# Gate biases spread by TensorE instead of broadcast loads, with the prologue's work in another order

## The diff under test

The gate biases are loaded as six rows of 512 (`bias_rows`, three of b_ih and three of b_hh), at the front of SyncE's queue; the four broadcast loads are gone. GpSimd builds `gate_rows`, a 0/1 matrix that picks and adds the rows; four matmuls write the spread biases into the banks of the gates, and ScalarE copies them to SBUF for the later steps. `bias_d` is no longer loaded in four strided loads but as rows and transposed by a small matmul. On ScalarE the copies of the taps come before the load of `tap_blocks`, and the first `xT` before the blocks of `toep_early`; of these it makes two, VectorE six, where it was four and four. `x_row_by_k` moves from ScalarE to VectorE. VectorE makes the low parts of its first nine weight blocks between evictions 3 to 11 of the early convolution, and the others behind all 16.

```diff
+    conv_b_by_k = place("conv_b_by_k", P, parts=KB)
+    bias_rows = place("bias_rows", D, parts=6)
+    gate_rows = place("gate_rows", 4 * P, parts=6)
...
+        FIRST_LOW = 3
+        ON_ACT, ON_DVE = range(0, 2), range(2, C0)
...
@@ sync
             sp.dma_start(x_row[:, :], x[:, 0, :]).then_inc(x_row_loaded, 16)
+            for n, source in enumerate((b_ih, b_hh)):
+                sp.dma_start(bias_rows[3 * n:3 * n + 3, :], source.rearrange("(g n) -> g n", g=3)).then_inc(
+                    bias_rows_loaded, 16)
             for b4 in range(4):
...
             load_weights(0, w_ih)
-            for tile, source in ((bias_rz, b_ih[0:N]), (bias_tmp, b_hh[0:N]),
-                                 (bias_in, b_ih[N:NG]), (bias_hn, b_hh[N:NG])):
-                sp.dma_start(tile[:, :], source.partition_broadcast(P)).then_inc(bias_loaded, 16)
@@ gpsimd
+            nc.gpsimd.tensor_tensor(
+                gate_rows[:, 0:2 * P].rearrange("p (g n) -> p g n", n=P),
+                ident[0:6, 0:2].unsqueeze(2).to_broadcast([6, 2, P]),
+                ident[0:6, 3:5].unsqueeze(2).to_broadcast([6, 2, P]), ALU.add).then_inc(gate_rows_set, 1)
+            nc.gpsimd.tensor_copy(
+                gate_rows[:, 2 * P:4 * P].rearrange("p (g n) -> p g n", n=P),
+                ident[0:6, 2:6:3].unsqueeze(2).to_broadcast([6, 2, P])).then_inc(gate_rows_set, 1)
...
-            pool.wait_ge(bias_loaded, 16 * 4)
-            nc.gpsimd.tensor_tensor(bias_rz[:, :], bias_rz[:, :], bias_tmp[:, :], ALU.add).then_inc(bias_rz_ready, 1)
@@ scalar
+            act.dma_start(conv_b_by_k[:, :].rearrange("k (q r) -> k q r", r=QUAD),
+                          conv_b.rearrange("(q k r) -> k q r", k=KB, r=QUAD)).then_inc(conv_b_by_k_loaded, 16)
+            act.wait_ge(hT_done, 1)
+            act.wait_ge(k_zeroed, 1)
+            nc.scalar.activation(tap_columns(k_full)[:, :, 0:T], tap_columns(ps_hT)[:, :, T:P],
+                                 ACT.Copy).then_inc(k_full_copied, 1)
+            nc.scalar.activation(hT_hi[:, :], ps_hT[:, :], ACT.Copy).then_inc(hT_hi_ready, 1)
             act.wait_ge(tap_pad_stored, 16 * 2)
             act.dma_start(tap_blocks[:, :].rearrange("p (u g) -> p u g", g=G0),
...
-            for q4 in range(QUADS):
-                act.dma_start(bias_d[q4 * QUAD:(q4 + 1) * QUAD, :],
-                              conv_b[q4 * P:(q4 + 1) * P].rearrange("(k r) -> r k", r=QUAD),
-                              allow_slow_non_contiguous=True).then_inc(conv_bias_loaded, 16)
...
+            act.wait_ge(bias_d_done, 1)
+            nc.scalar.activation(bias_d[:, :], conv_bank[0][:, 0:KB], ACT.Copy).then_inc(bias_d_ready, 1)
+            act.wait_ge(bias_d_ready, 1)
+            act.wait_ge(x_row_done, 1)
+            for k in range(KB):
+                nc.scalar.activation(xT[0][:, k * P:(k + 1) * P], ps_x0[:, k * P:(k + 1) * P], ACT.Identity,
+                                     bias=bias_d[:, k:k + 1],
+                                     scale=k_full[:, k * P + T - 1:k * P + T]).then_inc(y0_ready, 1)
             for c in range(2):
                 first = conv_b[c * UNIT:(c + 1) * UNIT]
                 act.dma_start(bias_pair[c * LATE:(c + 1) * LATE, :].rearrange("s (n g) -> s n g", g=UNIT),
...
-            act.wait_ge(x_row_loaded, 16)
-            nc.scalar.activation(x_row_by_k[:, :].rearrange("b (k q r) -> b q k r", k=KB, r=QUAD),
-                                 gate_in_order(x_row), ACT.Copy).then_inc(x_row_by_k_ready, 1)
...
+            for n, (tile, psum) in enumerate(((bias_rz[:, R:R + D], ps_r), (bias_rz[:, Z:Z + D], ps_z),
+                                              (bias_in[:, :], ps_in), (bias_hn[:, :], ps_hn))):
+                act.wait_ge(bias_spread, n + 1)
+                nc.scalar.activation(tile, psum[:, :], ACT.Copy).then_inc(bias_kept, 1)
             act.wait_ge(tap_blocks_loaded, 16)
             act.wait_ge(in_block_set, 1)
-            for c in range(C0 // 2):
+            for c in ON_ACT:
                 nc.scalar.activation(toep_early_block(c), tap_blocks[:, :].rearrange("p (u g) -> p u g", g=G0),
                                      ACT.Identity, scale=in_block[:, c:c + 1]).then_inc(toep_early_ready, 1)
-            act.wait_ge(conv_bias_loaded, 16 * (QUADS + 2))
-            act.wait_ge(x_row_done, 1)
-            for k in range(KB):
-                nc.scalar.activation(xT[0][:, k * P:(k + 1) * P], ps_x0[:, k * P:(k + 1) * P], ACT.Identity,
-                                     bias=bias_d[:, k:k + 1],
-                                     scale=k_full[:, k * P + T - 1:k * P + T]).then_inc(y0_ready, 1)
...
             high_weights(0)
-            act.wait_ge(bias_rz_ready, 1)
-            act.wait_ge(banks_opened, 1)
-            put_bias(ps_r, bias_rz[:, R:R + D], bias_r_put)
-            put_bias(ps_z, bias_rz[:, Z:Z + D], bias_z_put)
-            put_bias(ps_in, bias_in[:, :], bias_in_put)
-            put_bias(ps_hn, bias_hn[:, :], bias_hn_put)
@@ vector
+            dve.wait_ge(x_row_loaded, 16)
+            nc.vector.tensor_copy(in_order(x_row_by_k), gate_in_order(x_row)).then_inc(x_row_by_k_ready, 1)
...
-            for c in range(C0 // 2, C0):
+            for c in ON_DVE:
...
-            for n, (w, k, g) in enumerate(W_PARTS):
-                if n < NB0:
-                    early_evict(n)
-                if not on_pool(w, k, g):
-                    dve.wait_ge(w_hi_ready, n + 1)
-                    low_weights(nc.vector, w, k, g).then_inc(w_lo_ready, 1)
+            def low_part_of_weights(n):
+                dve.wait_ge(w_hi_ready, n + 1)
+                low_weights(nc.vector, *W_PARTS[n]).then_inc(w_lo_ready, 1)
+
+            own = [n for n, part in enumerate(W_PARTS) if not on_pool(*part)]
+            per_matrix = len(own) // 2
+            for n in range(NB0):
+                early_evict(n)
+                if FIRST_LOW <= n < FIRST_LOW + per_matrix:
+                    low_part_of_weights(own[n - FIRST_LOW])
+            for n in own[per_matrix:]:
+                low_part_of_weights(n)
@@ tensor
-            pe.wait_ge(hT_hi_ready, 1)
-            for psum in (ps_r, ps_z, ps_in, ps_hn):
-                mm = nc.tensor.matmul(psum[:, :], hT_hi[:, 0:P], hT_hi[:, :], start=True, stop=True)
-            mm.then_inc(banks_opened, 1)
...
+            pe.wait_ge(conv_b_by_k_loaded, 16)
+            nc.tensor.matmul(conv_bank[0][:, 0:KB], conv_b_by_k[:, :], ident[0:KB, 0:KB], start=True,
+                             stop=True).then_inc(bias_d_done, 1)
+
+            pe.wait_ge(gate_rows_set, 2)
+            pe.wait_ge(bias_rows_loaded, 16 * 2)
+            for n, psum in enumerate((ps_r, ps_z, ps_in, ps_hn)):
+                nc.tensor.matmul(psum[:, :], gate_rows[:, n * P:(n + 1) * P], bias_rows[:, :], start=True,
+                                 stop=True).then_inc(bias_spread, 1)
```

More of the change, by code:

```diff
@@ L146, in conv_residual_gru @@
     lag0_row = place("lag0_row", 8, parts=EARLY)
-    bias_tmp = place("bias_tmp", N)
+    conv_b_by_k = place("conv_b_by_k", P, parts=KB)
+    bias_rows = place("bias_rows", D, parts=6)
+    gate_rows = place("gate_rows", 4 * P, parts=6)
     assert top[0] <= w_at["hh"] + KB * NG * KW
@@ L168, in conv_residual_gru @@
         conv_b_rows_loaded = sem("conv_b_rows_loaded")
+        conv_b_by_k_loaded = sem("conv_b_by_k_loaded")
+        bias_d_done = sem("bias_d_done")
+        bias_d_ready = sem("bias_d_ready")
         bias_early_done = sem("bias_early_done")
@@ L183, in conv_residual_gru @@
         x_early_loaded = sem("x_early_loaded")
-        bias_loaded = sem("bias_loaded")
+        bias_rows_loaded = sem("bias_rows_loaded")
+        gate_rows_set = sem("gate_rows_set")
         conv_bias_loaded = sem("conv_bias_loaded")
-        bias_rz_ready = sem("bias_rz_ready")
         k_full_copied = sem("k_full_copied")
@@ L196, in conv_residual_gru @@
         w_lo_pool_ready = sem("w_lo_pool_ready")
-        banks_opened = sem("banks_opened")
+        bias_spread = sem("bias_spread")
+        bias_kept = sem("bias_kept")
         early_done = sem("early_done")
@@ L489, in _ @@
                           ).then_inc(tap_blocks_loaded, 16)
-            for q4 in range(QUADS):
-                act.dma_start(bias_d[q4 * QUAD:(q4 + 1) * QUAD, :],
-                              conv_b[q4 * P:(q4 + 1) * P].rearrange("(k r) -> r k", r=QUAD),
-                              allow_slow_non_contiguous=True).then_inc(conv_bias_loaded, 16)
+            act.wait_ge(k_full_ready, 1)
+            nc.scalar.activation(k_parts[:, :].rearrange("p (k j l) -> p k j l", l=2, j=P)[:, :, 0:T, 0],
+                                 tap_columns(k_full)[:, :, 0:T], ACT.Copy).then_inc(k_hi_ready, 1)
+            act.wait_ge(bias_early_done, 1)
+            nc.scalar.activation(bias_early[:, :], conv_bank[1][:, 0:G0], ACT.Copy).then_inc(bias_early_ready, 1)
+            act.wait_ge(bias_d_done, 1)
[6 more added lines that the diff above has]
```

(34 more changed lines are left out.)

## The computation

```python
# x: (128, 64, 512)   cond_2048: (128, 512), both the filter taps and the GRU's first state
def conv(x, w, b):          # depthwise, causal, 128 taps, over the 64 time steps
    return conv_general_dilated(x, w, (1,), [(K - 1, 0)], feature_group_count=D) + b

def cell(h, x):
    gi = x @ W_ih + b_ih
    gh = h @ W_hh + b_hh
    i_r, i_z, i_n = split(gi, 3)
    h_r, h_z, h_n = split(gh, 3)
    r = sigmoid(i_r + h_r)
    z = sigmoid(i_z + h_z)
    n = tanh(i_n + r * h_n)
    return (1.0 - z) * n + z * h

x = x + conv(x, cond_2048[:, None, :], L0_cond_b)
out = x + scan(cell, cond_2048, x)      # 64 steps
```

## The kernel as it stood

| | |
|---|---|
| median of 3 runs | 1217.28 us (1215.74 to 1217.77) |
| the profiled execution | 1216.7 us, span 1214.9 us |
| PE busy | 1172.7 us, 97% of the span |
| PEld busy | 974.9 us, 80% |
| DVE busy | 557.7 us, 46% |
| ACT busy | 470.1 us, 39% |
| POOL busy | 17.2 us, 1% |
| TensorE's granted clock, mean | 0.996 |
| DMA, whole span | 93.75 MB, mean 77 GB/s |

### One profiled run, no edit

One profiled execution on the slowest core, in us unless ns is written; L12 is line 12 of the kernel. 1 busy time (PEld: TensorE's weight loads), 2 busy tenths in 40 slices (PEclk: granted clock), 3 DMA queues, 4 the chain that ended last, 5 costly groups with the idle time before them and its releaser, 6 DMA issues.

```text
span 1214.9 us, 14944 instructions
## 1 busy us (share of the span) xinstructions
PE 1172.7 (97%) x5518; PEld 974.9 (80%) x5518; DVE 557.7 (46%) x939; ACT 470.1 (39%) x806; POOL 17.2 (1%) x19
## 2 busy tenths in 40 slices
PE   1998999999999999999999999999999999999997
PEld 1987887878888888888888888888888888888886
DVE  2737777766874333333343333433334334333333
ACT  4526665655663333233332333323333233333232
POOL 0400000000000000000000000000000000000000
PEclk9999999999999999999999999999999999999999
DMA  9988888788752111100111101111011110111100
GB/s 248 298 172 161 162 165 170 172 176 172 162 144 61 27 35 35 35 26 26 35 35 35 27 24 35 35 35 34 19 33 35 35 35 21 30 35 35 35 17 18
DMA packets 253026, 93.75 MB, mean 77 GB/s; under 512 B 177424, under 2 KB 247056, under 8 KB 250944
## 3 DMA queue, kind: packets, MB, share of 16 engines
q1 hardware_dynamic: 248896, 92.09, 32.5%
q10 hardware_dynamic: 4096, 1.22, 0.4%
HBM read 59.12 MB, written 34.14 MB: 77 GB/s over the span
## 4 chain that ended last, share of the span: by engine, by line
PE 92%; SPq 3%; DMA 2%; ACT 1%; DVE 1%; issue 1%; ACTq 0%; DVEq 0%
PE bank L795 83%; PE bank L818 3%; PE bank L757 2%; PE bank L784 2%; PE bank L819 1%; SPq L353 1%; SPq L364 1%; DMA xres<-stage 1%; DMA early<-early_result 1%; ACT toep_early L515 0%; DMA tap_pad<-tap_rows 0%; ACTq L491 0%; DVE stage L694 0%; SPq L338 0%; DMA h<-in_cond_dram 0%
## 5 line engine op out<-in xcount | busy, mean ns | idle before, releaser
L795 PE MATMUL bank<-w_ih_hi,xT_hi 128*128 128x512 f32 x768 | 309.4, 403 | 1.1 <-ACT bank L534 1.1
L795 PE MATMUL bank<-w_hh_hi,hT_hi 128*128 128x512 f32 x768 | 303.8, 396 | 0.0
L795 PE MATMUL bank<-w_ih_hi,xT_lo 128*128 128x512 f32 x768 | 300.8, 392 | 0.0
L795 PE MATMUL bank<-w_ih_lo,xT_hi 128*128 128x512 f32 x768 | 299.9, 391 | 0.0
L795 PE MATMUL bank<-w_hh_hi,hT_lo 128*128 128x512 f32 x768 | 299.9, 390 | 0.0
L795 PE MATMUL bank<-w_hh_lo,hT_hi 128*128 128x512 f32 x768 | 299.7, 390 | 0.0
L795 PEld LDWEIGHTS bank<-w_ih_hi,xT_lo 128*128 128x128 f32 x768 | 144.4, 188 | 31.9
L795 PEld LDWEIGHTS bank<-w_hh_hi,hT_lo 128*128 128x128 f32 x768 | 144.4, 188 | 31.2
L795 PEld LDWEIGHTS bank<-w_hh_lo,hT_hi 128*128 128x128 f32 x768 | 144.7, 188 | 27.9
L795 PEld LDWEIGHTS bank<-w_ih_hi,xT_hi 128*128 128x128 f32 x768 | 144.6, 188 | 27.8 <-ACT bank L534 1.5
L795 PEld LDWEIGHTS bank<-w_hh_hi,hT_hi 128*128 128x128 f32 x768 | 144.4, 188 | 28.0
(11 more groups left out here) (61 smaller groups left out, 884.8 us busy)
## 6 DMA issues: line engine op xcount, KB each, us to landing
x_unit<-in_x_dram SPq DMA_DIRECT2D x64, 256.0 KB, 4.6
out_dram<-outZ SPq DMA_DIRECT2D x256, 64.0 KB, 1.6
toep_ring<-kernel_parts SPq DMA_DIRECT2D x128, 96.0 KB, 3.0
xres<-stage SPq DMA_DIRECT2D x32, 384.0 KB, 4.5
xT<-xres SPq DMA_DIRECT2D x48, 256.0 KB, 2.7
early<-early_result SPq DMA_DIRECT2D x4, 1024.0 KB, 13.6
xT<-early SPq DMA_DIRECT2D x60, 64.0 KB, 2.0
w_ih_raw<-in_L_cond_W_ih_dram SPq DMA_DIRECT2D x12, 256.0 KB, 7.9
```

The costliest lines, as they stand in the source:

```text
L795: mm = nc.tensor.matmul(psum[:, :], a[:, rows], b[w][:, cols], start=False, stop=stop and n == 2, skip_group_check=True)
```

## Timing with the edit

Change in run time: -0.34%.

| | before | after |
|---|---|---|
| median | 1218.2 us (19 runs) | 1214.15 us (1211.89 to 1216.42, 19 runs) |
| ratio | | 0.9966, 95% interval 0.9958 to 0.9973 |
| span of the profiled execution | 1214.9 us | 1211.3 us |

The kernel is 0.34% faster, 4.1 us. The forecast was 1211.0 us, 6.2 us less than before, with a range that ended at 1213.8 us. The forecast started from 1217.28 us, the median of 3 runs; over 19 runs the kernel before took 1218.2 us, and so 0.9 us of the distance between 1211.0 and 1214.15 us belongs to the starting value.

A forecast was written before the change was run, and what follows sets the result against it. TensorE is busy nearly to the end from the first early convolution matmul, so its start was taken to bound the kernel: 1217.3 - 6.2 = 1211.1 us. Predicted 1211.0 us, range 1208.3 to 1213.8.

The forecast's parts named there:

- The starting value: Whole kernel before the change: 1217.3 us, from which the forecast subtracted its gain of 6.2 us.
- When the convolution can start: Prologue: x_early, landing at about 23.0 us, binds instead of ScalarE's blocks; early convolution starts 6.2 us sooner than 29.16 us.
- The matmuls that spread the biases: Prologue on TensorE: four fp32 matmuls, an estimated 4 us, fall in its idle time before 20 us.
- That this shift reaches the end: Early convolution and its store: 28.4 us and 7.08 us move along unchanged, so the 6.2 us are gained.
- That the DMA engines would keep pace: Behind the convolution's start: 1.5 MB of broadcasts less, some 6 us at 250 GB/s, so weights and stores should keep pace.
- The way named for the other side: Early result's store: DMA limits weight loads and stores, it lands as late as before, nothing gained, 1217.5 us; same 0.06.
- That later waits move with it: After the early result's store: later waits, set by loads issued behind that store, move with it; no separate size.

## Afterwards

### Why the prediction was wrong: the DMA engines, not the start of the convolution, set the next step

**The main cause.** The gain comes from the 1.5 MB of broadcast bias loads that are gone, and hardly from the earlier start. SyncE does not issue the loads for the bulk of the convolution before the last store of the early result has landed, and that landing is set by how many bytes the 16 DMA engines have to move before it: the four stores of 1 MB land about 2.4 us apart behind the last load of the weights, which came in at 55.7 us before the change and at 50.2 us after it. Six kernels show it. One has the four broadcast loads back in the place of the six rows. One keeps the whole change and adds the same 1.5 MB of reads, written to DRAM tensors that nobody reads (the broadcast loads wrote to SBUF). One is the kernel before with the bias part of the change alone. One is the changed kernel with the eight blocks of toep_early shared four and four between ScalarE and VectorE again. The landing is where the last store ends in the chain of waits. In the jobs of the unread traffic and of the bias rows alone the kernel before took 1218.6 us, in the others 1218.2 us.

| kernel | 1.5 MB of bias traffic | convolution starts, us | last store takes, us | it lands, us | time, us |
|---|---|---|---|---|---|
| before | yes | 29.16 | 7.08 | 65.4 | 1218.2 |
| changed, broadcast loads back | yes | 23.35 | 13.97 | 66.5 | 1218.74 |
| changed, same traffic unread | yes | 22.04 | 13.23 | 64.5 | 1218.32 |
| before, bias rows alone | no | 28.03 | 3.78 | 60.9 | 1214.86 |
| changed, blocks four and four | no | 25.63 | 5.89 | 60.7 | 1214.04 |
| changed | no | 22.77 | 7.98 | 59.9 | 1214.15 |

Within either group the start moves by 5 to 7 us, the store stretches by most of that, the landing moves by 1 to 2 us, and the time moves by less than 1 us. Between the groups the landing moves by about 5 us and the time by about 4 us.

**Step by step.**

- *The starting value.* The forecast was counted down from 1217.28 us, the median of three runs; nineteen runs gave 1218.2 us. That is 0.9 of the 3.15 us between the forecast of 1211.0 us and the 1214.15 us measured. The forecast's own sum comes to 1211.1 us, and its last line says 1211.0.
- *When the convolution can start.* The forecast said that ScalarE's blocks would no longer be last, that x_early would be, and that the start would move from 29.16 us to 23.0 us. It moved to 22.77 us, and the wait that ended last was x_early. This step held, though narrowly: ScalarE finished its blocks at 22.1 us and not near 20 us, 0.4 us before x_early landed. VectorE ended at 20.6 us, which is what six blocks at the 1.08 us of the trace before give; the 20.3 us of the forecast took them at 1.0 us. The matmuls that spread the biases took 7.17 us and not the 4 us put down for them, and ScalarE waited 3.5 us for them.
- *That this shift reaches the end.* This is the step that failed. It was argued that the convolution and the 7.08 us of the store "move along unchanged", so that the earlier start would be the gain. But 7.08 us is no cost of a 1 MB store: the same store took 3.78 us where the engines had less before it, and 13.97 us where they had more. It was mostly a wait in the DMA engines' queue. A duration that contains queueing shrinks when its issue comes later and grows when it comes sooner. With the traffic of the broadcasts put back and read by nobody, the convolution started 7.1 us sooner than in the kernel before, and the time was 1218.32 us against 1218.6 us: the earlier start alone gained nothing that could be measured.
- *That the DMA engines would keep pace.* The forecast priced the 1.5 MB at 6 us at 250 GB/s and used this only as the reason why DMA would not be in the way. It was the gain itself, and the price was near. The bytes alone moved the landing by 4.5 us (65.4 to 60.9 us, by taking them out of the kernel before) and by 4.6 us (59.9 to 64.5 us, by adding them to the changed one). The change moved it by 5.5 us. That the 6.2 us of the forecast came near this is luck: they were the shift of the start and not the bytes. The way named for the other side, that the store lands as late as before and nothing is gained, is what happens once the traffic is put back: 1218.3 us with the traffic alone, and the early start kept.
- *That later waits move with it.* This failed too, and the size was lost here, as far as one profiled execution of each kernel can tell. The 5.5 us at the landing were 6.0 us at the end of GRU step 4, nearly what the forecast wanted, and 3.1 us at the end of step 5; 3.6 us were left near the end. In step 5 VectorE needs a store of the bulk that SyncE issues, and SyncE was ahead by only 4.2 us (175.47 against 179.65 us). So TensorE waited 1.8 us longer there than in the kernel before (4.6 against 2.8 us). Then a stretch at a mean granted clock of 0.57 followed (181 to 185 us), mostly the lower of the two levels, 1.2 GHz; TensorE had been busy for 1.04 of the 5 us before it. The kernel before had 1.00 in the same stretch. Why SyncE's queue kept only 4.2 of its 5.5 us is not settled. With the store issued sooner in both kernels the wait was gone in both and their medians were 4.6 us apart (1214.6 and 1210.03 us) and not 4.1. This is too coarse, by some 2 us, to confirm or to refute that the stall takes back the 2 to 3 us that the two profiled executions show.

The Trainium skill says in "DMA: Bandwidth & Descriptors", section "Issuing engines are not separate DMA queues", that transfers issued by ScalarE, SyncE or GpSimd run on the same 16 DMA engines and interleave. The traces agree for the transfers of one issuer, SyncE: loads and stores shared engines that were busy at 9 tenths from about 22 us to 1 or 2 us before the landing, and 1.5 MB in front, read by nobody, made the last store take 13.23 us instead of 7.98 us. No run here compares issuers.

### What to carry to other kernels

Before you pass a shift through a DMA, look at the DMA busy share between the work that shifts and the landing. Where it is full, the landing is set by the bytes in front of it: count the bytes that the change takes away or adds, divide by the rate in those slices, and treat the time that a store "takes" as a wait. The rate leaves a range: by the 400 GB/s of the slices that served the broadcasts the 1.5 MB are an estimated 4 us, by the 250 GB/s of the forecast 6 us, and the landing moved by 4.5 us for them. Then look for the next place where a late issue is waited for, here a store in GRU step 5: a shift does not pass it by itself. A broadcast load to 128 partitions moves what it writes, here 1.5 MB for 12 KB of biases (HBM reads, too, were 1.56 MB less without them). A few rows spread by TensorE while it is idle took its place here, and the start of the convolution did not wait for them, by 0.4 us.

### What the runs showed of the hardware that was not expected

- The stores of the early result ran at 419 to 433 GB/s (slices of 1.25 us), the weight loads before them mostly at 205 to 260 GB/s, with the engines at 9 tenths or more in both. The Trainium skill's "DMA: Bandwidth & Descriptors", section "Where 436 GB/s comes from", puts the ceiling of the SBUF side at about 435 GB/s. The trace agrees: no slice of the stores comes to more than 433 GB/s.
- Fp32 matmuls of only 6 rows are slow. The four spreads, of 512 columns each, took 7.17 us, 1.8 us each at a granted clock of 1.00, where the forecast had 4 us for all four. The four throwaway matmuls that they replace, fp32r with 128 rows and 512 columns, took 2.1 us together in the kernel before. The spreads lay in TensorE's idle time, from 10.6 to 17.7 us:

```profile
L795 PEld LDWEIGHTS bank<-bias_rows,gate_rows x8: 328/332/332, 10.5 to 15.8; 6*128 6x128 f32 x8
L795 PE MATMUL bank<-bias_rows,gate_rows x8: 1056/1056/1196, 10.6 to 16.7; 6*128 6x512 f32 x8
```

(tile gate_rows of the changed kernel, duration ns min/median/max, first and last start; the trace has two records for each fp32 matmul.)
